# Decoder layer kernel: input rows normalised by groups, the two chained norms as one

**Profile.** The page is one execution under the profiler, slowest core; times in us unless marked ns, Lnnn a source line. Parts: engine busy times, 40 slices in busy tenths (PEclk is TensorE's granted clock), DMA queues, the critical chain, the costliest instruction groups (busy, mean ns, idle before and its releaser), DMA issues.

```text
span 1110.9 us, 18531 instructions
## 1 busy us (share of the span) xinstructions
PE 968.1 (87%) x5676; PEld 759.9 (68%) x5677; DVE 526.5 (47%) x1253; ACT 438.0 (39%) x908; POOL 332.4 (30%) x272
## 2 busy tenths in 40 slices
PE   0889898899859998798978789989999999999995
PEld 0445464554626666576767678879889889899994
DVE  7777777886553332766767674412112112112111
ACT  0443526253212222456454445334334334343342
POOL 1151532515101111544655553512122121221221
PEclk9999999998979999799999999999999999999998
DMA  9999900000000000000111602754552554444221
GB/s 330 306 280 285 259 2 1 1 0 1 1 0 1 0 0 1 1 1 19 41 39 41 206 26 74 231 158 94 168 139 43 160 145 112 122 114 115 39 39 24
DMA packets 82736, 100.48 MB, mean 90 GB/s; under 512 B 7040, under 2 KB 76160, under 8 KB 82688
## 3 DMA queue, kind: packets, MB, share of 16 engines
q1 hardware_dynamic: 72464, 86.04, 26.5%
q0 software_dynamic: 10224, 13.83, 7.0%
HBM read 53.92 MB, written 45.94 MB: 90 GB/s over the span
## 4 chain that ended last, share of the span: by engine, by line
PE 52%; DVE 17%; DMA 12%; issue 8%; POOL 5%; ACT 4%; DVEq 0%; POOLq 0%; SPq 0%; ACTq 0%
PE ps L1775 12%; PE ps L1764 10%; DMA out_x<-scr 9%; PE ps L1623 5%; PE ps L1631 5%; DVE reg L491 4%; PE ps L1728 2%; PE ps L1575 2%; PE ps L1560 2%; DMA scr<-slots 2%; DVE scr L814 2%; PE ps L1718 2%; PE ps L1707 1%; POOL slots L1394 1%; PE ps L1551 1%
## 5 line engine op out<-in xcount | busy, mean ns | idle before, releaser
L1285 ACT ACTIVATE reg<-ps,bup 128x128 f32<-128x128 f32 x440 | 161.2, 367 | 250.9 <-PE ps L1764 221.3
L1775 PE MATMUL ps<-r,reg 128*128 128x256 f32 x880 | 210.4, 382 | 1.8 <-DVE scr L863 1.6
L1764 PEld LDWEIGHTS ps<-scr,r 128*128 128x128 f32 x1760 | 205.4, 192 | 6.1 <-issue 3.3
L1764 PE MATMUL ps<-scr,r 128*128 128x128 f32 x1760 | 206.7, 275 | 1.7 <-issue 1.6
L1431 POOL DMA_INDIRECT out_x<-scr x55 | 86.3, 1568 | 326.0 <-DVE scr L863 223.1
L1775 PEld LDWEIGHTS ps<-r,reg 128*128 128x128 f32 x880 | 159.4, 191 | 20.4 <-DVE scr L863 3.1
L843 DVE COPY scr<-ps 128x256 f32<-128x256 f32 x56 | 23.8, 425 | 197.9 <-PE ps L1754 197.9
L1385 POOL TENSOR_TENSOR scr<-scr,smx 128x616 f32<-128x616 f32 x64 | 78.2, 1222 | 96.5 <-DVE smx L819 91.2
L1728 PE MATMUL ps<-reg,scr 128*128 128x128 f32 x640 | 83.9, 280 | 1.1 <-DVE scr L827 1.1
L1728 PEld LDWEIGHTS ps<-reg,scr 128*128 128x128 f32 x640 | 79.7, 197 | 4.0 <-issue 2.3
L860 DVE TENSOR_TENSOR scr<-ps,bdn 128x256 f32<-128x256 f32 x55 | 23.4, 425 | 114.9 <-POOLq L1436 73.1
(11 more groups left out here) (257 smaller groups left out, 1390.5 us busy)
## 6 DMA issues: line engine op xcount, KB each, us to landing
slots<-scr SPq DMA_DIRECT2D x12, 2421.0 KB, 26.2
r<-in_Wup SPq DMA_DIRECT2D x16, 1024.0 KB, 5.8
r<-in_Wdown SPq DMA_DIRECT2D x16, 1024.0 KB, 8.5
scr<-slots SPq DMA_DIRECT2D x56, 134.5 KB, 2.1
X<-in_x SPq DMA_DIRECT2D x4, 512.0 KB, 6.0
out_x<-X SPq DMA_DIRECT2D x4, 512.0 KB, 3.2
bdn<-in_bdown SPq DMA_DIRECT2D x16, 128.0 KB, 8.1
ctxR<-in_ctxR SPq DMA_DIRECT2D x1, 1280.0 KB, 9.3
```

Of the source, the lines that this page charges most:

```text
L1285: A(eT[:, m, :], bank(2 + m % 4, TW), ACT.Gelu, bias=bup[s][:, m:m + 1]).then_inc(S["d_gel"], 1)
L1764: ins = mm(bank(2 + m % 4, TW), wup[s][:, c, m * P:(m + 1) * P], xT[:, c, :], start=(c == 0), stop=(c == KB - 1))
L1775: ins = mm(ps[:, 6 + r, 0:D], eT[:, m, r * P:(r + 1) * P], wdn[s][:, m, :], start=(m == 0), stop=(m == HB - 1))
```

**Old kernel.**

| what | value |
|---|---|
| median time | 1112.42 us |
| profiled execution: its own time, span | 1112.79 us, 1110.9 us |
| mean granted TensorE clock | 0.97 |
| busy TensorE, VectorE, ScalarE, GpSimd | 968.1, 526.5, 438.0, 332.4 us |
| memory traffic in the first of 40 slices of the span | 330 GB/s |
| loads: rows of a group, consts, columns, in_proj | 512, 256, 25.5, 1160 KB |

**Task.**

```python
def _layernorm(x, axis=-1, eps=1e-05):              # outer norm
    m = jnp.mean(x, axis=axis, keepdims=True)
    v = jnp.var(x, axis=axis, keepdims=True)
    return (x - m) / jnp.sqrt(v + eps)

# inside the block: its own norm of that result, with weights
x = x + _mamba2(_layernorm(x, ln1_w, ln1_b), in_proj_w, ...)
x = x + _mlp(_layernorm(x, ln2_w, ln2_b), fc_w, ...)
return x
# around it
x = x + block(_layernorm(x))
```

**Change tried.** The rows of the first group are loaded first, then consts, columns and in_proj under a semaphore of their own; the rest of the rows and parameters follow. Both norms are computed from one set of statistics: with variance v the outer factor is (v + e)^-1/2, and the factor of both together (v(1 + e) + e^2)^-1/2. ScalarE takes both as exp(-ln/2) and writes nrm and HR straight from X with a scale and a bias. For the next groups this work stands in the token loop: statistics in its first block, moments in its second, the shift in its third. The pad row and the wait for the output weights move behind the start.

```diff
 @block.sync
-            for g in range(NG):
+            def load_rows(g):
                 sp.dma_start(X[:, g * TG:(g + 1) * TG, :], ...).then_inc(x_in[g], 16)
-            prm = [consts, headmask, iota12, tokid, colv, rowv, win, wout]      (in short)
-            for dst, src in prm:
-                sp.dma_start(dst, src).then_inc(prm_in, 16)
+            load_rows(0)
+            consts, colv, win -> first_in;  rowv -> row_in                      (in short)
+            load_rows(1)
+            wout -> wout_in;  headmask, iota12, tokid -> prm_in                 (in short)
+            load_rows(2)
+            load_rows(3)
 @block.vector
-            for i in range(NT): ... c(dve.bn_stats(st[:, i, :], X[:, i, :]))
-            moments(0, NT).then_inc(S["ln_var"], 1)
...
-            for i in range(NT):
-                c(TS(HR[:, i, :], X[:, i, :], mean[:, i:i + 1], rstd[:, i:i + 1], ALU.subtract, ALU.mult))
-            for i in range(NT):
-                c(dve.bn_stats(st[:, i, :], HR[:, i, :]))
-            moments(0, NT).then_inc(S["ln_var"], 1)
...
+            def input_stats(g):
+                dve.wait_ge(x_in[g], 16)
+                for j in range(TG):
+                    c(dve.bn_stats(st[:, TG * g + j, :], X[:, TG * g + j, :]))
+            def input_moments(g):
+                f()
+                c(moments(TG * g, TG, eps=0.0))
+                f()
+                v = var[:, TG * g:TG * g + TG]
+                c(TS(vpair[:, g, 0, :], v, 1.0, EPS, ALU.mult, ALU.add))
+                TS(vpair[:, g, 1, :], v, 1.0 + EPS, EPS * EPS, ALU.mult, ALU.add).then_inc(S["ln_var"], 1)
+            def input_shift(g):
+                dve.wait_ge(S["ln_std"], g + 1 + 1)
+                dve.sem_inc(dve_pad, 1)
+                STT(npair[:, g, :, :], mean..., -1.0, rpair[:, g, :, :], ALU.mult, ALU.mult).then_inc(S["ln_nb"], 1)
+            input_stats(0)
+            input_moments(0)
+            input_shift(0)
...
                     if j + 1 < TG:
                         before(j + 1)
                         if g + 1 < NG:
-                            row_norm(g + 1, j)
-                            if j == TG - 2:
-                                row_norm(g + 1, TG - 1)
+                            if j == 0:
+                                input_stats(g + 1)
+                            elif j == 1:
+                                input_moments(g + 1)
+                            else:
+                                input_shift(g + 1)
                     main(j)
...
+                dve.wait_ge(S["hr_ready"], g + 1 + 1)
 @block.scalar
+            def input_roots(g):
+                act.wait_ge(S["ln_var"], g + 1 + 1)
+                A(lpair[:, g, :, :], vpair[:, g, :, :], ACT.Ln).then_inc(S["ln_ln"], 1)
+                act.wait_ge(S["ln_ln"], g + 1 + 1)
+                A(rpair[:, g, :, :], lpair[:, g, :, :], ACT.Exp, scale=-0.5).then_inc(S["ln_std"], 1)
+            def rows_normed(g):
+                act.wait_ge(S["ln_nb"], g + 1 + 1)
+                act.wait_ge(S["nT_ps"], KB * g + 1)
+                for j in range(TG):
+                    ins = A(nrm[:, j, :], X[:, TG * g + j, :], ACT.Identity, bias=npair[:, g, 1, j:j + 1], scale=rpair[:, g, 1, j:j + 1])
+                ins.then_inc(S["n_ready"], 1)
+            def rows_kept(g):
+                for j in range(TG):
+                    ins = A(HR[:, TG * g + j, :], X[:, TG * g + j, :], ACT.Identity, bias=npair[:, g, 0, j:j + 1], scale=rpair[:, g, 0, j:j + 1])
+                ins.then_inc(S["hr_ready"], 1)
...
                     if j > 0:
                         squares(j - 1)
+                    if j == 2 and g + 1 < NG:
+                        rows_normed(g + 1)
+                    if j > 0:
                         out_turned(j - 1)
                         out_kept(j - 1)
+                    if j == 1 and g + 1 < NG:
+                        input_roots(g + 1)
+                if g + 1 < NG:
+                    rows_kept(g + 1)
                 squares(TG - 1)
 @block.tensor
-            pe.wait_ge(prm_in, 8 * 16)
+            pe.wait_ge(first_in, 3 * 16)
-            pe.wait_ge(S["wout_ready"], IB + 1)
...
+                    if g == 0 and j == 0:
+                        pe.wait_ge(S["wout_ready"], IB + 1)
```

More of the change, by code:

```diff
@@ L115, in build @@
         rstd = sb("rstd", [P, NT])
+        vpair, lpair, rpair, npair = (sb(n, [P, NG, 2, TG]) for n in ("vpair", "lpair", "rpair", "npair"))
         la = sb("la", [P, NT])
@@ L231, in build @@
         x_in = [sem(f"x_in{g}") for g in range(NG)]
-        prm_in, mlp_in, att_in = (sem(n) for n in ("prm_in", "mlp_in", "att_in"))
+        first_in, row_in, wout_in, prm_in, mlp_in, att_in = (
+            sem(n) for n in ("first_in", "row_in", "wout_in", "prm_in", "mlp_in", "att_in"))
         exp_in = [sem(f"exp_in{s}") for s in range(2)]
@@ L238, in build @@
         dve_pad, pool_pad, act_pad, pe_pad, sp_pad = (sem(n) for n in ("dve_pad", "pool_pad", "act_pad", "pe_pad", "sp_pad"))
-        dve_names = ("ln_var n_ready nT_ready dt_abs dt_w a_ready conv_done xdt_ready gm_ready w_ready y1_ready "
+        dve_names = ("ln_var ln_nb nT_ready dt_abs dt_w a_ready conv_done xdt_ready gm_ready w_ready y1_ready "
                      "state_ready yg_ready rms_var h_done "
@@ L246, in build @@
                     "d_nT_ps lg_ps pos_ps t_ps u_ps dn_ps").split()
-        act_names = ("op_ready ln_std dt_e dt_lw x_ev x_act z_act c_exp xs_ready e_ready ss_ready rms_ln rms_std yT_ready "
+        act_names = ("op_ready ln_ln ln_std n_ready hr_ready dt_e dt_lw x_ev x_act z_act c_exp xs_ready e_ready ss_ready rms_ln rms_std yT_ready "
                      "b_std b_gel c_ln c_std p_ready pT_ready cxT_ready d_ln d_std d_exp d_gel aneg_exp c_nT c_q d_nT").split()
@@ L286, in _ @@
             xv = t["x"].rearrange("b (t p) d -> p (b t) d", p=P)
-            for g in range(NG):
+            def load_rows(g):
                 sp.dma_start(X[:, g * TG:(g + 1) * TG, :], xv[:, g * TG:(g + 1) * TG, :]).then_inc(x_in[g], 16)
[L289 to L293, removed]
-            for dst, src in prm:
-                sp.dma_start(dst, src).then_inc(prm_in, 16)
-            assert len(prm) == 8
+            load_rows(0)
+            sp.dma_start(consts[:, :, :], t["consts"].rearrange("c p n -> p c n")).then_inc(first_in, 16)
+            sp.dma_start(colv[:, :], t["cols"]).then_inc(first_in, 16)
+            sp.dma_start(win, t["in_proj"].rearrange("(k p) e -> p k e", p=P)).then_inc(first_in, 16)
+            sp.dma_start(rowv[:, :], t["rows"].partition_broadcast(P)).then_inc(row_in, 16)
+            load_rows(1)
+            sp.dma_start(wout, t["out_proj"].rearrange("(k p) d -> p k d", p=P)).then_inc(wout_in, 16)
+            sp.dma_start(headmask[:, :], t["headmask"]).then_inc(prm_in, 16)
+            sp.dma_start(iota12[:, :], t["iota12"]).then_inc(prm_in, 16)
+            sp.dma_start(tokid[:, :], t["tokid"]).then_inc(prm_in, 16)
+            load_rows(2)
+            load_rows(3)
             sp.dma_start(wfc, t["fc"].rearrange("(k p) f -> p k f", p=P)).then_inc(mlp_in, 16)
@@ L405, in _, with moments @@
             TT, TS, STT = dve.tensor_tensor, dve.tensor_scalar, dve.scalar_tensor_tensor
-            def moments(a, m, st=st, mean=mean, var=var):
+            def moments(a, m, st=st, mean=mean, var=var, eps=EPS):
                 s = slice(a, a + m)
@@ L415, in moments @@
                 c(STT(var[:, s], lb[:, s], 0.25, lb[:, s], ALU.mult, ALU.mult))
-                c(TS(lc[:, s], lc[:, s], 1.0 / D, EPS, ALU.mult, ALU.add))
+                c(TS(lc[:, s], lc[:, s], 1.0 / D, eps, ALU.mult, ALU.add))
                 f()
@@ L423, in _ @@
             c(dve.memset(wg[:, :, E:], 0.0))
-            for i in range(NT):
[L426 to L429, removed]
-            moments(0, NT).then_inc(S["ln_var"], 1)
-            dve.wait_ge(S["ln_std"], 1 + 1)
-            c(dve.reciprocal(rstd[:, :], std[:, :]))
-            restart()
-            for i in range(NT):
-                c(TS(HR[:, i, :], X[:, i, :], mean[:, i:i + 1], rstd[:, i:i + 1], ALU.subtract, ALU.mult))
@@ L436, in _ @@
-            f()
-            for i in range(NT):
-                c(dve.bn_stats(st[:, i, :], HR[:, i, :]))
-            f()
-            moments(0, NT).then_inc(S["ln_var"], 1)
[L442 to L451, removed]
-            sm = {k: v[:, :, :] for k, v in small.items()}
[L455 to L461, removed]
+            def input_stats(g):
+                dve.wait_ge(x_in[g], 16)
+                for j in range(TG):
+                    c(dve.bn_stats(st[:, TG * g + j, :], X[:, TG * g + j, :]))
@@ new lines, in input_moments @@
+            def input_moments(g):
[8 more added lines that the diff above has]
+                dve.sem_inc(dve_pad, 1)
+                STT(npair[:, g, :, :], mean[:, TG * g:TG * g + TG].unsqueeze(1).to_broadcast([P, 2, TG]), -1.0, rpair[:, g, :, :],
```

(36 more changed lines are left out.)

**Effect.** New time over old: 0.9863, so faster.

The kernel after takes 1098.05 us (median of four runs, 1097.73 to 1098.30) against 1113.76 us of the kernel before (four runs, 1111.64 to 1115.47). The ratio is 0.9863, 95% interval 0.9842 to 0.9885: faster by 1.4%, 15.7 us. The profiled execution took 1097.73 us, its span is 1095.9 us against 1110.9.

A forecast was written before the change was run, and what follows sets the result against it. Until 30.47 us TensorE was taken to wait for the norm chain of VectorE's statistics and normalisations over the row blocks. The sum was 1112.4 - 19 - 4.5 + 1.5 = 1090 us, range 1083 to 1099.

The forecast's parts named there:

- The start: Before TensorE's first transposes: only the first group's rows and 1.95 MB of loads precede them; start near 11.5 us, 19 us gained.
- I allow 0.5 us a group: Token loop, second block: about ten tiny VectorE operations for the next group cost 0.5 us a group, 1.5 in all.
- the forecast's case for the other side: in_proj lands near 18 us; GpSimd waits and ScalarE cost some 5 us in three groups; 1113 us; same 0.03, slower 0.01.
- 1.5 us sooner: Token loop, third block: one tiny operation replaces two row normalisations; block closes about 1.5 us sooner, 4.5 us in three groups.
- ScalarE's added work: Token loop: ScalarE's eight normalisations a group fall into its idle time; no cost in the sum.

**Why the prediction was right in its direction and 8 us off in its size.**

The forecast was 1090 us, with 1083 to 1099 as range; 1098.05 came, 1 us inside its upper end. It was the sum of three terms: 19 us gained at the start, 4.5 us gained in the third blocks of the token loops, 1.5 us lost in VectorE's added work there. The first held, the other two did not, and a fourth was missing. The distances below are those between output transposes, with which TensorE turns each finished block of 128 rows.

**The start: right, and the main cause of the gain.** The forecast had the first transposes near 11.5 us, because only four blocks of rows and, with them, 1.95 MB of loads stand before them. They start at 11.23 us instead of 30.47, 19.2 us sooner, when the normalised rows were ready at 11.1 us, where the forecast had 11. The new norm is not enough by itself. With the loads and waits put back and only the norm new, the transposes started at 20.10 us, when the output weights had landed and been scaled, and the whole took 1110.18 us, ratio 0.998 with an interval of 0.9953 to 1.0006. Of its 10.4 us at the start 2.6 were left at the MLP, because the losses told below came in it too. The new loads without the new norm were not run; in the trace of the kernel before, the rows were ready at 30.33 us and the scaled output weights at 20.91, which speaks for the norm as the longer of the two.

**"I allow 0.5 us a group" for VectorE's added work: this step failed.** It had no wait for GpSimd in it. The nine small operations of the moments, 0.15 to 0.17 us each at the start of the kernel, stand where GpSimd runs four multiplies in a row, and those of them that were caught by a multiply ended only when it did: 54.83, 56.69 and 58.92 us for three operations on four columns, 54.81, 56.67 and 58.89 for GpSimd's multiplies. Together they held VectorE for 5.5 us, and the block's next output came 1.73 us later, in each of three groups: 5.2 us instead of 1.5. With statistics and moments moved behind the convolution, where GpSimd idles, the nine operations took 1.1 us, the first MLP matmul came 3.9 us sooner and the whole took 1092.82 us (ratio to before 0.9788 to 0.9878, which overlaps the 0.9842 to 0.9885 of the kernel after). The step into the second block stayed at 10.68 us even so, because TensorE's clock now fell in it; with the clock kept up it was 9.02 (below). So either of the two is enough for the loss there, and only without both does it go. The wait for GpSimd could be read in the trace of the kernel before, where two row normalisations in the third block took 3.29 us; it was named in the forecast's case for the other side ("wait for GpSimd one by one", some 5 us a group together with ScalarE), and left out of the likely sum.

The Trainium skill ("SBUF — State Buffer", "Who interferes with whom") states that GpSimd and VectorE share a pair of ports as an exclusive lock, for which VectorE instructions with two inputs in SBUF contend, and those of tensor_scalar that enter a 2-port mode. The trace agrees: tensor_tensor, tensor_scalar and scalar_tensor_tensor waited (0.89, 2.20 and, for the one small operation left in the third block, 0.90 us), the four statistics with one input took 1.39 us together beside a running multiply, and the multiply at the head of the block, which has one input in PSUM, took 0.69 us.

**"1.5 us sooner" in the third block: right in sign, 0.6 us in size.** The two row normalisations that waited for GpSimd are gone, and the multiply behind them no longer waits for them. But the next multiply of VectorE, on 128x1024, now runs while GpSimd works, and takes 2.62 us instead of 1.21. It was counted as if the wait vanished; most of it passed to the next instruction of the same kind. That makes 1.8 us instead of 4.5 in three groups. With the moments moved away this multiply took 1.55 us and the third block 6.93 instead of 8.28, 1.35 us sooner: near the forecast.

**The clock: a term that the sum did not have.** Before, the granted clock fell once in each of the first three groups and for twice as long in the fourth, beginning where TensorE waits for ScalarE anyway. After, each of the first three groups has more of it: one fall in the second block of the first group, where VectorE already holds things up; one twice as long as before at 103 to 110 us, which goes with 0.8 us more ahead of the second group's first output transpose; and one at 205 us in the fourth block of the third group, which takes 1.6 us more. Together 2.4 us. That a fall costs time is shown: with the moments moved, the second block was free of VectorE's waits and still took 10.68 us, its 16 matmuls 3.17 us at a granted clock of 0.50. With two idle matmuls of 128x512 just ahead of it the clock stayed at 1.00, the same matmuls took 2.00 us and the step 9.02, in all three groups, and the kernel took 1089.50 us. The level of 0.50 is 1.2 of 2.4 GHz, and the Trainium skill ("TensorE: Matmul & The Clock Gate", "What's actually happening") states that there are only these two levels; the trace agrees, with 0.50 in the middle of a fall and 1.00 around it. Why the clock falls at that place in the new kernel and not in the old one stays open: TensorE was busy 1.88 of 3 us before the fall in the new one, and 1.79 of 3 us at the same place of the old one, where it stayed full.

**ScalarE's added work costs nothing, as forecast.** With two instead of eight row operations a group the steps between output transposes stayed at 10.81 and 7.69 us.

The sum of what was measured up to the first MLP matmul: 19.2 - 5.2 + 1.8 - 2.4 = 13.4, and the trace has 13.8 (the rest is 0.4 us of small shifts). Behind it 1.2 us more of the span are gained in stages that the change leaves alone. The first of them, the MLP up to the last matmul of its first layer, took 100.1 us instead of 101.6, at a mean granted clock of 0.99 instead of 0.97; so this part goes with the clock and is luck, as far as the traces show. No run isolates it.

Against the 22 us of the forecast the two spans differ by 15.0. The second blocks took 3.7 us more than allowed, the third blocks gave 2.7 us less, and the clock took 2.4 us; the 1.2 us behind the MLP's start and small shifts came back.

**What to carry to other kernels.**

When small VectorE operations are moved into a gap, look at what GpSimd does in that gap: the price here was the rest of GpSimd's instruction, or of two, for each operation that waited, however few elements it had. Put them where GpSimd is idle. When TensorE goes from one limit to another, look at its granted clock in the same stretch before counting the gain, and take a wait that disappears from one instruction as gone only when the next one of its kind has also been seen running beside GpSimd.

**What the runs showed of the hardware.**

A waiting VectorE operation can lose twice: the mean on 128x4 elements began at 56.72 us, GpSimd's multiply ended at 57.66, the next one had started at 57.63, and the mean ended at 58.92, after that one. The wait goes in the other direction too: GpSimd's multiply on 64x512 took 1.03 us at 56.63, with no large VectorE multiply beside it, and 2.02 us at 47.83, while VectorE's multiply on 128x1024 ran until 48.95.

Two matmuls whose result nobody reads, put into a gap of 1.26 us and filling all of it, kept the granted clock at 1.00 through the second block in three of three groups. Without them it fell there in three of three groups of the otherwise same kernel. Falls elsewhere stayed, and one of them became longer (164 to 172 us). Four more such matmuls in each group took away all falls up to the MLP, and the MLP then began at 296.9 us against 297.4: what they took in time was nearly what the clock gave back. The kernel with two was the fastest of this study, at 1089.50 us, though its interval overlaps those of its neighbours.
